# A last group of ten tiles instead of fourteen, first-stage loads and stores rearranged, x groups at other places

**Trace summary.** How to read it: one execution, slowest core, us unless ns; L and a number is a source line. 1 busy time by engine, 2 the same in 40 slices (tenths; PEclk the granted TensorE clock), 3 DMA queues, 4 the chain that set the end, 5 groups by cost and what they waited for, 6 DMA issues and landing times.

```text
span 1991.1 us, 58479 instructions
## 1 busy us (share of the span) xinstructions
PE 1915.3 (96%) x15358; PEld 1864.3 (94%) x15358; DVE 1755.4 (88%) x4096; ACT 1519.5 (76%) x3781; POOL 1490.3 (75%) x1588
## 2 busy tenths in 40 slices
PE   6799998899999999999999999999999999999999
PEld 5689987799999999999999999999999999999998
DVE  8679988879999999789899997999999979989997
ACT  5568867678887887778788877888888768777886
POOL 7777777777777777777777777777777777777774
PEclk9899999999999999999999999999999999999999
DMA  8877776777777777777777777777787877777774
GB/s 280 301 225 223 239 222 194 215 206 233 240 238 236 235 239 221 213 230 235 231 234 233 236 231 223 234 233 233 234 235 235 234 208 235 240 230 234 237 237 139
DMA packets 255679, 458.38 MB, mean 230 GB/s; under 512 B 74712, under 2 KB 171185, under 8 KB 255574
## 3 DMA queue, kind: packets, MB, share of 16 engines
q1 hardware_dynamic: 180558, 255.95, 40.9%
q0 software_dynamic: 74144, 201.03, 35.1%
q10 hardware_dynamic: 872, 0.17, 0.1%
HBM read 398.94 MB, written 50.70 MB: 226 GB/s over the span
## 4 chain that ended last, share of the span: by engine, by line
PE 73%; DVE 7%; DMA 7%; issue 5%; POOL 4%; SPq 1%; ACT 1%; DVEq 0%; ACTq 0%; POOLq 0%
PE bank L1303 8%; PE bank L1336 7%; PE bank L1306 7%; PE bank L1304 7%; PE bank L1307 7%; PE bank L1305 7%; PE bank L1337 7%; PE bank L1280 7%; POOL area L672 4%; DMA e_in<-in_edge_attr 3%; PE bank L1235 2%; PE bank L1251 2%; PE bank L1268 2%; PE bank L1264 2%; PE bank L1263 2%
## 5 line engine op out<-in xcount | busy, mean ns | idle before, releaser
L672 POOL DMA_INDIRECT area<-P_dram,idx x1498 | 1417.3, 946 | 457.9 <-issue 407.9
L825 ACT ACTIVATE hhi<-bank 128x512 fp32r<-128x512 f32 x784 | 473.0, 603 | 297.4 <-DVE bank L1060 185.5
L1060 DVE TENSOR_TENSOR bank<-bank,area 128x512 f32<-128x512 f32 x749 | 518.6, 692 | 39.4 <-DMA area<-P_dram,idx 19.3
L1091 DVE SCALAR_TENSOR_TENSOR hlo<-bank,hhi 128x512 fp32r<-128x512 f32 x784 | 537.2, 685 | 11.3 <-ACT hhi L825 2.7
L1303 PE MATMUL bank<-whi,ehi 128*128 128x256 f32 x1568 | 512.2, 327 | 9.7 <-DVE hlo L1091 9.5
L1071 DVE TENSOR_TENSOR elo<-bank,ehi 128x256 fp32r<-128x256 f32 x784 | 328.5, 419 | 146.6 <-ACT ehi L819 131.1
L1336 PE MATMUL bank<-hhi,oh 128*128 128x258 f32 x1568 | 450.4, 309 | 0.3 <-DVE hlo L1091 0.3
L1306 PE MATMUL bank<-Qhi,ohT 128*128 128x256 f32 x1568 | 443.2, 283 | 0.0
L1307 PE MATMUL bank<-Qlo,ohT 128*128 128x256 f32 x1568 | 442.8, 282 | 0.0
L1304 PE MATMUL bank<-wlo,ehi 128*128 128x256 f32 x1568 | 442.6, 282 | 0.0
L1305 PE MATMUL bank<-whi,elo 128*128 128x256 f32 x1568 | 442.4, 282 | 0.0
(11 more groups left out here) (127 smaller groups left out, 2446.5 us busy)
## 6 DMA issues: line engine op xcount, KB each, us to landing
e_in<-in_edge_attr SPq DMA_DIRECT2D x112, 896.0 KB
row<-local_row_dram SPq DMA_DIRECT2D x112, 448.0 KB, 5.0
area<-P_dram,idx POOLq DMA_INDIRECT x1498
sums_dram<-zeros SPq DMA_DIRECT2D x116, 129.0 KB
win<-sums_dram SPq DMA_DIRECT2D x112, 129.0 KB
sums_dram<-win_out SPq DMA_DIRECT2D x111, 129.0 KB
P_dram<-area SPq DMA_DIRECT2D x25, 512.0 KB, 4.7
S_in<-sums_dram SPq DMA_DIRECT2D x95, 129.0 KB
```

The lines of the kernel that those rows point to most:

```text
L672: nc.gpsimd.indirect_dma_start(out=P_in[:, b, t, :], out_offset=None, in_=P_dram[:, :], in_offset=bass.IndirectOffsetOnAxis(ap=idx[:, g.k ...
L825: nc.scalar.activation(hhi[:, v.k % 2, :, 0:HID], pre[v.k % 2], ACT.Relu).then_inc(s.hi_ok, 1)
L1060: nc.vector.tensor_tensor(pre[b], pre[b], P_in[:, g.k % 2, 2 * at:2 * at + 2, :], ALU.add).then_inc(s.pre_ok, 1)
L1091: nc.vector.scalar_tensor_tensor(hlo[:, b, :, 0:HID], pre[b], 0.0, hhi[:, b, :, 0:HID].bitcast(f32), ALU.max, ALU.subtract).then_inc(s.lo_ ...
```

**Timings so far.**

| | before |
|---|---|
| time, median of 3 | 1991.71 us |
| the profiled execution: its own time, its span | 1992.89 us, 1991.1 us |
| granted TensorE clock, mean | 0.992 |
| busy: PE, PEld, DVE | 1915.3, 1864.3, 1755.4 us |
| busy: ACT, POOL | 1519.5, 1490.3 us |
| DMA | 458.38 MB, 255679 packets, mean 230 GB/s |

**Task.**

```python
h = jnp.maximum(_layernorm(x, axis=-1), 0.0)
rel_inputs = jnp.concatenate([h[src], h[dst], edge_attr], axis=-1)
rel_effects = _mlp(rel_inputs, re_w1, re_b1, re_w2, re_b2)      # relu between the two layers
agg_effects = jax.ops.segment_sum(rel_effects, dst, num_segments=12500)
effect_inputs = jnp.concatenate([h, agg_effects], axis=-1)
out = x + _mlp(effect_inputs, ea_w1, ea_b1, ea_w2, ea_b2)
```

**Change tried.** The last group (`NG - 1` = 111) takes 1280 edges in 10 tiles, so there are 782 pairs and not 784. The x groups move from 0, 18, 42, 66, 90 to 0, 10, 34, 58, 82. In the first stage the x loads from the fifth on are issued by ScalarE, the last one as 48 and 5 partitions; the receivers are made local to their group and put into row order by ScalarE; the 111 full rows are stored as 96 and 15 and the last row by itself. VectorE takes the statistics of the first x group within the stage. SyncE issues the first group's loads before the last five stores of P, and the receivers' buffer and the normalised tiles swap their places in `e_in` for it. TensorE makes the first Q and the first transposes before it waits for the last P. At the end, the last window is read ahead of the sums of the two end tiles, and TensorE transposes these behind all edge steps and not before the last one.

```diff
+    REAL = E - (NG - 1) * GE
+    TL = 2 * (-(-REAL // (2 * L)))
+    GL = TL * L
-    NU = NG * PAIRS
+    NU = (NG - 1) * PAIRS + TL // 2
-    X_GROUPS = (0, 18, 42, 66, 90)
+    X_GROUPS = (0, 10, 34, 58, 82)
+    DECIDED = 20
-        GROUP_LOOPS = [(4, 16), (20, 40), (44, 64), (68, 88), (92, 108)]
+        GROUP_LOOPS = [(4, 8), (12, 16), (20, 32), (36, 56), (60, 80), (84, 108)]
...
-        spread = of_stage1[:, 2 * QUAD * D:2 * QUAD * D + GE]
+        spread = of_stage1[:, 0:GE]
-        h_quad = of_stage1[:, 0:2 * QUAD * D]...
+        h_quad = of_stage1[:, GE:GE + 2 * QUAD * D]...
...
# SyncE
                 def store_locals():
...
-                    sp.dma_start(local_row_dram, local_row[0:NG, :]).then_inc(s.local_st, 16)
+                    sp.dma_start(local_row_dram[0:96, :], local_row[0:96, :]).then_inc(s.local_st, 16)
+                    sp.dma_start(local_row_dram[96:NG - 1, :], local_row[96:NG - 1, :]).then_inc(s.local_st, 16)
+                    sp.dma_start(local_row_dram[NG - 1:NG, 0:GL], last_row[NG - 1:NG, :]).then_inc(s.local_st, 16)
...
                 def group_step(g):
-                    if g.within(NG):
+                    if g.within(NG) and not (g.turn is None and g.k == 0):
                         load_group(g)
...
                         if stored.turn is None and stored.k == NG - 2:
-                            sp.wait_ge(s.win_st, 16 * (NG - 1))
+                            load_window(g.back(1), node_after, [g.back(-1)])
                             for i in range(2):
                                 sp.dma_start(end_S[:, i, :], ...).then_inc(s.end_S_in, 16)
-                        load_window(g.back(1), node_after, [g.back(-1)])
+                        else:
+                            load_window(g.back(1), node_after, [g.back(-1)])
...
                 def windowed():
+                    sp.wait_ge(s.begins_in, 32)
+                    sp.wait_ge(s.hT_ok, 2)
+                    load_hTw(Step(0), window(Step(0)))
+                    sp.wait_ge(s.local_st, 64)
+                    load_row(Step(0))
+                    load_col(Step(0))
+                    sp.wait_ge(s.range_ok, 1)
+                    load_features(Step(0))
+                    sp.wait_ge(s.zeroed, 1)
+                    for q in range(DECIDED, NQ):
+                        store_P(Step(q))
+                        if q < DECIDED + 4:
+                            zero_tile(Step(q - DECIDED))
# GpSimd, gather(g)
-                        for u in range(PAIRS):
+                        for u in range(TL // 2 if g.turn is None and g.k == NG - 1 else PAIRS):
# ScalarE
+                def load_x(c):
+                    act.wait_ge(s.h_ok, 2 * (c - 3))
+                    act.dma_start(x_quads[:, 2 * c % RING:2 * c % RING + 2, :], ...)
...
+                    even = ROWS // 16 * 16
+                    act.dma_start(x_quads[0:even, LASTQ % RING, :], rest_rows[0:even, :])...
+                    act.dma_start(x_quads[even:ROWS, LASTQ % RING, :], rest_rows[even:ROWS, :])...
+                    if q == 2:
+                        act.wait_ge(s.less_ok, 1)
+                        nc.scalar.activation(local[0:NG, :], recv[0:NG, :], ACT.Identity, bias=less_first[0:NG, 0:1])...
+                    if q in (5, 7):
...
+                        nc.scalar.copy(local_row[0:NG, tiles].rearrange("g (t p) -> g t p", p=L), ...)
# TensorE
-                    if q == 16:
+                    if q == 14:
...
-                pe.wait_ge(s.P_ok, 2 * NQ)
...
                     make_Q(Step(0))
                     transpose_features(Step(0))
-                    run(pe, NU + 2, edge_step, UNROLL, EDGE_LOOPS)
+                    pe.wait_ge(s.P_ok, 2 * NQ)
+                    run(pe, NG * PAIRS + 2, edge_step, UNROLL, EDGE_LOOPS)
...
-                    edge_step(Step(NU + 2))
```

More of the change, by code:

```diff
@@ L186, in bass_gnn_preln_layer_kernel @@
         first = early(1)
+        less_first = early(1)
         lead = early(1)
@@ L202, in bass_gnn_preln_layer_kernel @@
         of_stage1 = e_in[:, :, :, :].rearrange("p b t d -> p (b t d)")
-        spread = of_stage1[:, 2 * QUAD * D:2 * QUAD * D + GE]
+        spread = of_stage1[:, 0:GE]
         recv = spread.bitcast(i32)
-        h_quad = of_stage1[:, 0:2 * QUAD * D].rearrange("p (b t d) -> p b t d", b=2, t=QUAD)
+        h_quad = of_stage1[:, GE:GE + 2 * QUAD * D].rearrange("p (b t d) -> p b t d", b=2, t=QUAD)
         row = sb("row", [L, 2, GE], bf16)
+        last_row = row[:, 1, 0:GL]
         col = sb("col", [L, 2, TG])
@@ L254, in bass_gnn_preln_layer_kernel @@
         o_out = sb("o_out", [L, 2, D])
-        names = """c2_in w1a_in b1_in weights_in ident0 consts zeroed dst_in first_ok lead_ok local_ok spread_ok range_ok outside_ok
+        names = """c2_in w1a_in b1_in weights_in ident0 consts zeroed dst_in first_ok less_ok lead_ok local_ok spread_ok range_ok outside_ok
             faults_ok flag_ps flag_ok tail_masked tail_cols row_ok local_st x_pad x_fill x_rest_in x_in0 x_in1 x_in2 x_in3 x_tile0 x_tile1 xs_ok xa_ok xd_ok xr_ok xn_ok hsT_ok iota_again whi_ok wlo_ok picks bias_hi bias_lo fills begins_in
@@ L427, in store_locals, with tiles_of, edge_slice @@
                     sp.dma_start(local_dram, local[0:NG, :]).then_inc(s.local_st, 16)
-                    sp.wait_ge(s.row_ok, 2)
-                    sp.dma_start(local_row_dram, local_row[0:NG, :]).then_inc(s.local_st, 16)
-                def edge_slice(g, size):
+                    sp.wait_ge(s.row_ok, 3)
+                    sp.dma_start(local_row_dram[0:96, :], local_row[0:96, :]).then_inc(s.local_st, 16)
+                    sp.dma_start(local_row_dram[96:NG - 1, :], local_row[96:NG - 1, :]).then_inc(s.local_st, 16)
+                    sp.dma_start(local_row_dram[NG - 1:NG, 0:GL], last_row[NG - 1:NG, :]).then_inc(s.local_st, 16)
+                def tiles_of(g):
+                    return TL if g.turn is None and g.k == NG - 1 else TG
+                def edge_slice(g):
                     if g.turn is None:
-                        e0 = TAIL0 if g.k == NG - 1 else g.k * GE
-                        return slice(e0, e0 + size)
+                        return slice(E - GL, E) if g.k == NG - 1 else slice(g.k * GE, (g.k + 1) * GE)
                     assert g.last < NG - 1
-                    return bass.ds(g.i * GE, size)
+                    return bass.ds(g.i * GE, GE)
                 def load_idx(g):
@@ L442, in load_idx @@
                         apart(sp)
-                    sp.dma_start(idx[:, g.k % 4, :], src[edge_slice(g, GE)].rearrange("(p t) -> p t", t=TG)).then_inc(idx_sem[g.k % 4], 16)
+                    sp.dma_start(idx[:, g.k % 4, 0:tiles_of(g)], src[edge_slice(g)].rearrange("(p t) -> p t", t=tiles_of(g))).then_inc(idx_sem[g.k % 4], 16)
                 load_idx(Step(0))
                 load_idx(Step(1))
[L447 to L451, removed]
+                for q in range(DECIDED):
                     if q == 11:
@@ L467, in window, with load_hTw @@
                     return windows[key]
-                def load_group(g):
+                def load_hTw(g, node):
                     b = g.k % 2
-                    node = window(g)
                     if g.least(2):
@@ L475, in load_group, with load_row @@
                     sp.dma_start(hTw[:, b, :], hT_all[:, bass.ds(node, WIN)]).then_inc(hTw_sem[b], 16)
+                def load_row(g):
+                    b = g.k % 2
                     if g.least(2):
@@ L478, in load_group, with load_features @@
                         apart(sp)
-                    sp.dma_start(row[:, b, :], local_row_dram[bass.ds(g.i, 1), :].rearrange("o e -> (o e)").partition_broadcast(L)).then_inc(row_sem[b], 16)
+                    sp.dma_start(row[:, b, 0:tiles_of(g) * L], local_row_dram[bass.ds(g.i, 1), 0:tiles_of(g) * L].rearrange("o e -> (o e)").partition_broadcast(L)).then_inc(row_sem[b], 16)
+                def load_features(g):
+                    b = g.k % 2
                     if g.least(2):
@@ L482, in load_group, with load_col @@
                         apart(sp)
-                    sp.dma_start(e_in[:, b, :, :], edge_attr[edge_slice(g, GE), :].rearrange("(p t) d -> p t d", t=TG)).then_inc(e_sem[b], 16)
+                    sp.dma_start(e_in[:, b, 0:tiles_of(g), :], edge_attr[edge_slice(g), :].rearrange("(p t) d -> p t d", t=tiles_of(g))).then_inc(e_sem[b], 16)
+                def load_col(g):
+                    b = g.k % 2
                     if g.least(2):
@@ L486, in load_group @@
                         apart(sp)
-                    sp.dma_start(col[:, b, :], local_dram[bass.ds(g.i, 1), :].rearrange("o (p t) -> (o p) t", t=TG)).then_inc(col_sem[b], 16)
+                    sp.dma_start(col[:, b, 0:tiles_of(g)], local_dram[bass.ds(g.i, 1), GE - tiles_of(g) * L:GE].rearrange("o (p t) -> (o p) t", t=tiles_of(g))).then_inc(col_sem[b], 16)
+                def load_group(g):
+                    load_hTw(g, window(g))
```

(67 more changed lines are left out.)

6 lines of the change are left out of this document (removed).

**Outcome.** The edit hardly moved the run time (-0.25%).

The kernel after the change took 1987.01 us, the median of 11 runs (1985.50 to 1989.21); the kernel before, run beside it, 1991.71 us (1989.04 to 1996.40). The ratio is 0.9975, with a 95% interval from 0.9967 to 0.9982, which is 5.0 us less (3.6 to 6.6). The profiled execution took 1987.01 us, its span is 1985.2 us, at a mean clock of 0.995. The profiled execution of the kernel before was 1.2 us longer than its median, so that differences of the two traces come out larger than those of the times. Of the runs further down, two executions, of 3077.39 us (first stage alone) and 4775.37 us (row order by ScalarE), were in a slow state: the ratios leave them out, the medians don't.

The account below looks back on a forecast made before the run. The prediction took GpSimd's queue of gathers to bound the kernel nearly everywhere. Four gathers less (-5.0), tail loss (+1.5) and fewer waits (-1.0) gave -4.5 us, so 1987.2 us, range 1984.0 to 1990.8 us.

Parts of the forecast that it names:

- GpSimd's queue bounds the kernel nearly everywhere, and the end is its last gather plus a tail of 21 us: Whole kernel: GpSimd's 1498 P gathers, 1.252 us apiece, bound it nearly everywhere; the end is the last gather plus 21 us.
- Moving the x groups can only remove what the queue lost on waits, at most 3 us: Gather queue: earlier x groups let TensorE catch up sooner, removing only waits, at most 3 us; 1 us was counted.
- The P gathers still start near 96 us: End of the first stage: the 70 x gathers and their 1.25 us each stay, so P gathers start near 96 us.
- Four gathers less are 5.0 us: Last group, cut to ten tiles: four gathers of 1.25 us leave the queue's end, 5.0 us, and the last sum moves along.
- In the tail some 1.5 us are given back, as a window's store and reading back and the end tiles' transposes come to light: Tail: window store and read-back under five pairs, not seven, and end-tile transposes behind the last pair lose 1.5 us.
- The sum as it was made: Whole kernel: -5.0 us for four gathers, +1.5 us in the tail, -1.0 us from fewer waits, giving -4.5 us.

**Why the prediction was right in its time and not in its account.**

The forecast was 1987.2 us with a range of 1984.0 to 1990.8 us; the kernel took 1987.01 us. The time was right. Two steps of the reasoning were not, what bounds the end and when the P gathers start, and their errors in the sum largely cancelled: that the forecast came within 0.2 us is luck.

The main cause of the gain is twofold. First, the ten-tile last group has four gathers and two pairs of tiles less. With 14 tiles put back into the last group the kernel took 2.4 us (medians) to 4.0 us (ratios) more. That run can't part GpSimd's four gathers from TensorE's two pairs; both traces reach the last group at 6.1 and 6.4 us behind the gathers, near the least distance that TensorE reaches beside its node work (about 6 us), which speaks for the gathers. Second, the x groups' new places shorten TensorE's lag behind the gathers at the end. (An x group is one whose senders were gathered in the first stage, so TensorE works on it while GpSimd runs ahead by a group.) With the old places put back the kernel took 2.1 to 3.4 us more, and with only the x groups moved in the old kernel 2.0 to 3.3 us less (ratio 0.9990, interval 0.9980 to 0.9999). The rearranged first stage is no cause: alone it made the kernel slower, ratio 1.0018 (1.0009 to 1.0027).

**"GpSimd's queue bounds the kernel nearly everywhere, and the end is its last gather plus a tail of 21 us": this step failed.** The gathers do follow each other with hardly a gap (1.252 us apiece), but that an engine never rests doesn't make it the one that sets the end. On the page before, the chain that ended last lies to 73% on TensorE and to 4% on GpSimd. Before the change, the last sum over gathered rows started 9.0 us behind its gather. With only the x groups moved, it started 3.7 us behind a gather that came at the same time as before (1969.58 against 1969.77 us). So 4 to 5 us of that tail were TensorE's lag in the profiled execution, and less in a usual one: moving the x groups was worth 2.0 to 3.3 us in the times. Behind every x group TensorE is about 31 us behind the gathers and wins back 1.3 us in a group (17.5 us of gathers against 16.2 us of its own work). With the last x group at 90 there are 21 groups to go, which is just enough to come down to the floor of about 6 us if TensorE waits for nothing else. Before the change it waited 3.5 us for edge features on that way and was 11.3 us behind in the last group. With the first stage alone changed it waited for none and was 6.6 us behind. With 82 there are 29 groups, and 3.4 us of the same waits were made good (6.1 us).

**"Moving the x groups can only remove what the queue lost on waits, at most 3 us": this followed from the same step and looked at the wrong quantity.** In the two traces the waits on the queue give 1.6 us: (1966.19 - 98.86) / 1493 = 1.2507 us apiece against 1.2518. The distance at the end gives another 4.2 us, which the sum put at nothing: it let the last sum move with its gather.

**"The P gathers still start near 96 us": missed.** These gathers of the senders' rows of P, the bulk of GpSimd's queue, started at 98.86 us. Two things moved. The x gathers were done 3.6 us sooner (the last starts at 90.92 and not 94.55 us), because the two copies that put the receivers into row order no longer ran on VectorE; on it they had stretched two gathers from 0.94 to 2.69 and 2.76 us. But then GpSimd waited 7.0 us for the last store of P, since SyncE had been given the first group's loads and the zeros to issue among the last five stores. With the stores of P put first the gathers started at 91.80 us and the kernel took 1982.54 us, ratio 0.9960 (0.9946 to 0.9973): the change left 3.0 us (ratios, hardly outside their noise) to 4.5 us (medians) there.

**"Four gathers less are 5.0 us": right on the queue.** With 14 tiles put back, the last gather started 4.9 us later (1971.13 against 1966.19 us).

**"In the tail some 1.5 us are given back, as a window's store and reading back and the end tiles' transposes come to light": right, 1.8 us.** From the last sum over gathered rows to the end it was 12.33 us before and 14.17 us after; with 14 tiles put back, and with them the transposes ahead of the last step, it was 12.3 us again. What came late was not the window that is read back but the end tiles' sums. In the kernel after, the window stored at 1969.31 us took 2.07 us, and the sums read behind it 2.20 us. TensorE waits 0.63 us for them, and their transposes with the copy behind them take another 1.2 us (1974.60 to 1975.78 us), before it can go on.

The sum as it was made, -5.0 + 1.5 - 1.0 = -4.5 us, against the traces: -5.0 for the gathers, -1.6 for waits, -4.2 for the lag, +3.1 for the start, +1.8 in the tail, together -5.9 us of span (-5.0 us in the times by the ratio). The two missing terms, -4.2 and +3.1, largely cancel.

That GpSimd was too far ahead explains a null result. With only the row-order copies moved off VectorE in the old kernel, the P gathers started 2.3 us sooner (93.53 us) and the time stayed the same, ratio 0.9998 (0.9989 to 1.0007). GpSimd may be two groups ahead, no more, as P rows have two buffers; between 111 and 132 us it already was, so it waited until the 2.3 us were gone.

What stays open: the first stage alone cost 3.6 us (1.8 to 5.4), of which its later start explains 2.05 us at most. Its only trace is that of its fastest execution, whose span was 3.3 us shorter than that of the kernel before. By the ratios the x groups are worth 2.0 us in the old kernel and 3.4 us in the new one, and the first stage costs 3.6 us with the old x groups and 1.0 us with the new ones; whether these parts really depend on each other the noise doesn't let one tell. Added one after the other, x groups, first stage, ten tiles, the ratios give -2.0, +1.0 and -4.0 us, which is the -5.0 us of the whole; each of these is uncertain by 2 to 3 us either way.

**What to carry to other kernels.**

Where two engines run nearly balanced, read the distance between an item's arrival and its use along the whole span and not the gaps of one of them: where the distance is at its floor the producer sets the pace, where it is above, the consumer does, and a change helps only if the one in charge at the end gains. What the consumer has to catch up with belongs early enough that it can work off the backlog before the end, with room for waits on loads. And loads hoisted ahead of stores on one issuing engine are not free if another engine's queue starts with the last of those stores.

**What the runs showed of the hardware.**

A strided VectorE copy from fp32 to bf16 of 112x896 elements, all in SBUF, held up the GpSimd gather that was running beside it: 2.69 and 2.76 us against 0.94 us, with copies of 2.15 and 2.14 us, and never when ScalarE did the copy (1.75 us for one in the kernel after). In the Trainium skill, "GPSIMD Engine Reference", section "Specifications", says that GpSimd's SBUF interfaces are shared with VectorE, with contention for VectorE instructions in a 2-port mode or with two SBUF inputs. The trace agrees with the sharing; no run here shows in which mode the copy ran.

The time of one gather is not quite the same in every trace: its mean was 946 ns in the profile after and 948 ns with the P stores first. Over 1494 gathers 2 ns are 3 us, as much as the parts of this change are worth; it may be a reason for runs of one kernel that lie 4 us apart (1985.50 to 1989.21 us). As each kernel has one profiled execution, no run shows whether the difference belongs to the execution or to the kernel.

The last rows of x, 53 partitions and 106 KB in one load, took from 64.37 to 74.08 us in the kernel before, 9.7 us, and VectorE waited 0.8 us for them. The twelve loads of x of 512 KB took 4.0 to 11.5 us, in the median 7.6 us. In the Trainium skill, "DMA: Bandwidth & Descriptors", section "Why a DMA increments its semaphore by 16 and not by 1", says that a transfer is split over the largest number of DMA engines up to 16 that divides its outer dimension, which for 53 is one. The trace agrees in so far as this load took as long as loads of five times its size. How many engines it ran on is not shown, and no run here loads it in the new way alone. With the first stage alone slower, no gain from it is seen at the end.
